# Cross attention with a running maximum over four key sets instead of four partial outputs joined per batch

### Which function is being tuned?

```python
def _L0_xattn_ref(encoder_hc, decoder_hq, w_sim, b_sim, W_qv, b_qv):
    import jax, jax.numpy as jnp
    import numpy as np
    B, L_ENC, L_DEC, D = (16, 128, 128, 256)
    d = encoder_hc.shape[-1]
    w1, w2, w3 = (w_sim[:d], w_sim[d:2 * d], w_sim[2 * d:])
    Sim = (encoder_hc @ w1)[:, :, None] + (decoder_hq @ w2)[:, None, :] + jnp.einsum('bid,bjd->bij', encoder_hc * w3, decoder_hq) + b_sim[0]
    A = jax.nn.softmax(Sim, axis=2)
    hq_hat = jnp.einsum('bij,bjd->bid', A, decoder_hq)
    Batt = jax.nn.softmax(jnp.max(Sim, axis=2), axis=1)
    hc_bar = jnp.einsum('bi,bid->bd', Batt, encoder_hc)[:, None, :]
    hc_hat = jnp.broadcast_to(hc_bar, encoder_hc.shape)
    feats = jnp.concatenate([encoder_hc, hq_hat, encoder_hc * hq_hat, encoder_hc * hc_hat], axis=-1)
    hcq = feats @ W_qv + b_qv
    return hcq

```

### Which lines change?

The maximum of a set is combined with that of the sets before it, so `negmax` is a running one. ScalarE takes `alpha`, the exponential of the old less the new maximum, one number per query. VectorE scales the sum and the output so far by `alpha` and adds the new set's, straight from `pO`; after the last set it divides by the sum. The per-batch `join` and the partial outputs are gone.

```diff
@@ -200,12 +200,11 @@
         negmax = m.sb("negmax", [P, B * IT * CS])
         maxes = m.sb("maxes", [P, B * IT * CS])
         sums = m.sb("sums", [P, B * IT * CS])
-        part, wn = g.part, g.wn
-        below, w8, wl = (m.sb(n, [P, IT, CS]) for n in ("below", "w8", "wl"))
-        total, rtotal = m.sb("total", [P, IT]), m.sb("rtotal", [P, IT])
+        alpha = m.sb("alpha", [P, B * IT * CS])
+        total, rtotal = m.sb("total", [P, B * IT]), m.sb("rtotal", [P, B * IT])
         names = ("q_raw_ok", "qh_ok", "ql_ok", "scored", "maxed", "neg_ok", "exp_ok", "turned", "pth_ok", "ptl_ok",
-                 "multiplied", "part_ok", "cNh_ok", "cNl_ok", "below_ok", "w8_ok",
-                 "join", "ew1_ok")
+                 "multiplied", "part_ok", "cNh_ok", "cNl_ok", "alpha_ok",
+                 "total_ok", "recip_ok", "hq_ok", "ew1_ok")
         s = {n: m.sem(n) for n in names}
         s["cTh_ok"], s["cTl_ok"], T_in, N_in = g.cTh_ok, g.cTl_ok, g.T_in, g.N_in
         PRO = 11
@@ -329,9 +328,10 @@
                         col = (b + st // CS) * (IT * CS) + (it * CS + st % CS)
                         act.activation(prob[st % 2][:, it, :], pS[:, it, :], ACT.Exp, bias=negmax[:, bass.ds(col, 1)],
                                        accum_out=sums[:, bass.ds(col, 1)]).then_inc(s["exp_ok"], 1)
-                    if k == SLOTS + 6:
-                        wait_at(act, s["below_ok"], b, 1, 1)
-                        act.activation(w8[:, :, :], below[:, :, :], ACT.Exp).then_inc(s["w8_ok"], 1)
+                        if st % CS:
+
+                            act.activation(alpha[:, bass.ds(col, 1)], negmax[:, bass.ds(col - 1, 1)], ACT.Exp,
+                                           bias=negmax[:, bass.ds(col, 1)], scale=-1.0).then_inc(s["alpha_ok"], 1)
 
                 high_of_q(0, 0)
                 passes(slot)(act)
@@ -383,38 +383,32 @@
                     dve.tensor_tensor(q[1][:, :, :], q_raw[:, :, :], q[0][:, :, :].bitcast(F32),
                                       ALU.subtract).then_inc(s["ql_ok"], 1)
 
-                def join(b, part_no):
-
-
-                    def link(ins, step):
-                        ins.then_inc(s["join"], 1)
-                        wait_at(dve, s["join"], b, JOIN, step)
-                    cols = bass.ds(b * (IT * CS), IT * CS)
-                    if part_no == -2:
-                        top = g.rowmax[:, bass.ds(b * IT, IT)]
-                        mx = maxes[:, cols].rearrange("p (t c) -> p t c", c=CS)
-                        link(dve.tensor_reduce(top, mx, AX.X, ALU.max), 1)
-                        dve.tensor_tensor(below[:, :, :], mx, top.unsqueeze(2).broadcast_to([P, IT, CS]),
-                                          ALU.subtract).then_inc(s["below_ok"], 1)
-                    elif part_no == -1:
-                        wait_at(dve, s["w8_ok"], b, 1, 1)
-                        link(dve.tensor_tensor(wl[:, :, :], w8[:, :, :],
-                                               sums[:, cols].rearrange("p (t c) -> p t c", c=CS), ALU.mult), 2)
-                        link(dve.tensor_reduce(total[:, :], wl[:, :, :], AX.X, ALU.add), 3)
-                        link(dve.reciprocal(rtotal[:, :], total[:, :]), 4)
-                        link(dve.tensor_tensor(wn[:, :, :], w8[:, :, :],
-                                               rtotal[:, :].unsqueeze(2).broadcast_to([P, IT, CS]), ALU.mult), 5)
-                    else:
-                        c = part_no
-                        for it in range(IT):
-                            acc = g.hq[:, b * IT + it, :]
-                            if c == 0:
-                                ins = dve.tensor_scalar(acc, part[:, it, c, :], wn[:, it, c:c + 1], None, ALU.mult)
-                            else:
-                                ins = dve.scalar_tensor_tensor(out=acc, in0=part[:, it, c, :], scalar=wn[:, it, c:c + 1],
-                                                               in1=acc, op0=ALU.mult, op1=ALU.add)
-                        link(ins, 6 + c)
-                JOIN = 5 + CS
+                def take_part(b, n):
+
+                    bb, st, it = b + n // (IT * CS), n // 2 % CS, n % 2
+                    col = bass.ds(bb * (IT * CS) + (it * CS + st), 1)
+                    row = bass.ds(bb * IT + it, 1)
+                    acc = g.hq[:, row, :].rearrange("p a d -> p (a d)")
+                    wait_at(dve, s["multiplied"], b, SLOTS, 2 * n + 2)
+                    if st == 0:
+                        dve.tensor_copy(total[:, row], sums[:, col]).then_inc(s["total_ok"], 1)
+                        dve.tensor_copy(acc, pO[it][:, 0:D]).then_inc(s["part_ok"], 1)
+                        return
+                    done = n // (IT * CS) * IT * (CS - 1)
+                    wait_at(dve, s["alpha_ok"], b, IT * (CS - 1), done + (st - 1) * IT + it + 1)
+                    wait_at(dve, s["total_ok"], b, SLOTS // 2, n - 1)
+                    dve.scalar_tensor_tensor(out=total[:, row], in0=total[:, row], scalar=alpha[:, col], in1=sums[:, col],
+                                             op0=ALU.mult, op1=ALU.add).then_inc(s["total_ok"], 1)
+                    wait_at(dve, s["part_ok"], b, SLOTS // 2, n - 1)
+                    dve.scalar_tensor_tensor(out=acc, in0=acc, scalar=alpha[:, col], in1=pO[it][:, 0:D],
+                                             op0=ALU.mult, op1=ALU.add).then_inc(s["part_ok"], 1)
+                    if st == CS - 1:
+                        dve.tensor_scalar(g.rowmax[:, row], negmax[:, col], -1.0, None, ALU.mult)
+                        wait_at(dve, s["total_ok"], b, SLOTS // 2, n + 1)
+                        dve.reciprocal(rtotal[:, row], total[:, row]).then_inc(s["recip_ok"], 1)
+                        wait_at(dve, s["recip_ok"], b, IT, it + 1)
+                        wait_at(dve, s["part_ok"], b, SLOTS // 2, n + 1)
+                        dve.tensor_scalar(acc, acc, rtotal[:, row], None, ALU.mult).then_inc(s["hq_ok"], 1)
 
                 def slot(b, k, last_batch):
                     if k == SLOTS and not last_batch:
@@ -426,12 +420,6 @@
                         wait_at(dve, s["pth_ok"], b, SLOTS, u + 1)
                         dve.tensor_tensor(pt[u % 2][1][:, :, :], pT[u % 2][:, :, :], pt[u % 2][0][:, :, :].bitcast(F32),
                                           ALU.subtract).then_inc(s["ptl_ok"], 1)
-                    if k == SLOTS + 7:
-                        join(b, -1)
-                        if not last_batch:
-                            join(b, 0)
-                    if k > SLOTS + 7 and not last_batch:
-                        join(b, k - (SLOTS + 7))
                     if k >= 2 and k % 2 == 0 and not (last_batch and k - 2 >= SLOTS):
                         n = (k - 2) // 2
                         st, it = n // 2, n % 2
@@ -490,7 +478,7 @@
         names = ("wmh_ok", "wml_ok", "rm_ok", "rmall_ok", "below_ok", "wx_ok", "wxall_ok", "chain",
                  "wnorm_ok", "hc_done", "hcT_ok", "turned", "hqTh_ok", "hqTl_ok", "eTh_ok", "eTl_ok", "eh_raw_ok",
                  "ehh_ok", "ehl_ok", "w14_raw_ok", "w14h_ok", "w14l_ok", "mixed", "x1_ok", "half_ok", "stats_ok",
-                 "mv_ok", "var_ok", "rstd_ok", "n2_ok", "n2_turned", "joined", "nTh_ok", "nTl_ok")
+                 "mv_ok", "var_ok", "rstd_ok", "n2_ok", "n2_turned", "nTh_ok", "nTl_ok")
         s = {n: m.sem(n) for n in names}
 
         with nc.Block() as block:
@@ -578,7 +566,6 @@
                             mm = pe.matmul(pC[:, kt * B + b:kt * B + b + 1], g.e[:, t, kt * P:(kt + 1) * P],
                                            wnorm[:, t:t + 1], start=it == 0, stop=it == IT - 1)
                 mm.then_inc(s["hc_done"], 1)
-                pe.wait_ge(s["joined"], CS)
                 turn(g.hq, B - 1, s["turned"])
                 for b in range(B):
                     for it in range(IT):
@@ -622,25 +609,11 @@
                 dve.scalar_tensor_tensor(out=rm[:, :], in0=g.rowmax[:, :], scalar=g.bsim[:, 0:1], in1=g.ew1[:, :],
                                          op0=ALU.add, op1=ALU.add).then_inc(s["rm_ok"], 1)
 
-                def join(c):
-
-                    if c:
-                        dve.wait_ge(s["joined"], c)
-                    for it in range(IT):
-                        acc = g.hq[:, (B - 1) * IT + it, :]
-                        if c == 0:
-                            ins = dve.tensor_scalar(acc, g.part[:, it, c, :], g.wn[:, it, c:c + 1], None, ALU.mult)
-                        else:
-                            ins = dve.scalar_tensor_tensor(out=acc, in0=g.part[:, it, c, :], scalar=g.wn[:, it, c:c + 1],
-                                                           in1=acc, op0=ALU.mult, op1=ALU.add)
-                    ins.then_inc(s["joined"], 1)
-                join(0)
                 dve.wait_ge(s["rmall_ok"], 1)
                 pairs = lambda a: a[:, :].rearrange("p (b t) -> p b t", t=IT)
```

(19 more changed lines are left out.)

### Where does the old version spend its time?

One profiled execution on the slowest core, in us unless ns is written; L12 is line 12 of the kernel. 1 busy time (PEld: TensorE's weight loads), 2 busy tenths in 40 slices (PEclk: granted clock), 3 DMA queues, 4 the chain that ended last, 5 costly groups with the idle time before them and its releaser, 6 DMA issues. The chain is left out here.

```text
span 737.9 us, 12360 instructions
## 1 busy us (share of the span) xinstructions
PE 612.5 (83%) x4078; PEld 535.0 (73%) x4078; DVE 468.6 (63%) x1101; ACT 388.4 (53%) x752; POOL 358.5 (49%) x280
## 2 busy tenths in 40 slices
PE   3799988988998856749899999996697699899970
PEld 1598967876897756738678888875694598799960
DVE  5746485577558436752489999998458588433333
ACT  3466644654663513222489999987314406166620
POOL 2677655674775323322244455533175274235545
PEclk9899999999999985969999999999898999999995
DMA  8253432241537870002111111201334012436435
GB/s 295 71 214 120 202 135 114 114 155 72 223 118 179 100 109 21 1 8 85 58 37 37 36 36 36 78 1 58 121 146 171 1 58 92 149 97 227 157 112 149
DMA packets 28870, 77.34 MB, mean 105 GB/s; under 512 B 3776, under 2 KB 15744, under 8 KB 23968
## 3 DMA queue, kind: packets, MB, share of 16 engines
q1 hardware_dynamic: 27296, 72.66, 30.9%
q0 software_dynamic: 1536, 4.20, 2.1%
HBM read 60.92 MB, written 15.93 MB: 104 GB/s over the span
## 5 line engine op out<-in xcount | busy, mean ns | idle before, releaser
L352 POOL TENSOR_TENSOR cross_cNl<-sets_rawN,cross_cNh 128x1024 fp32r<-128x1024 f32 x32 | 77.2, 2414 | 48.0 <-ACT cross_cNh L303 47.6
L427 DVE TENSOR_TENSOR cross_ptl<-cross_pT,cross_pth 128x512 fp32r<-128x512 f32 x64 | 44.1, 690 | 85.8 <-ACT cross_pth L317 85.6
L345 POOL TENSOR_TENSOR sets_cTl<-sets_rawT,sets_cTh 128x1024 fp32r<-128x1024 f32 x30 | 72.8, 2427 | 48.1 <-ACT sets_cTh L296 47.7
L77 PE MATMUL cross_pO<-cross_cNh,cross_pth 128*128 128x256 f32 x256 | 79.1, 309 | 11.4 <-DVE cross_ptl L427 11.4
L1001 POOL TENSOR_SCALAR all_lent<-all_lent,heads_recip 128x256 f32<-128x256 f32 x90 | 46.2, 527 | 79.9 <-DVE heads_recip L1040 79.9
L330 ACT ACTIVATE cross_prob<-cross_pS,cross_negmax 128x1024 f32<-128x1024 f32 x32 | 35.7, 1115 | 85.0 <-DVE cross_negmax L442 83.3
L79 PE MATMUL cross_pO<-cross_cNh,cross_ptl 128*128 128x256 f32 x256 | 73.6, 288 | 0.0
L78 PE MATMUL cross_pO<-cross_cNl,cross_pth 128*128 128x256 f32 x256 | 73.6, 287 | 0.0
L954 ACT ACTIVATE all_lent<-all_lent,heads_negmax 128x256 f32<-128x256 f32 x128 | 63.2, 498 | 0.1
L77 PEld LDWEIGHTS cross_pO<-cross_cNh,cross_pth 128*128 128x128 f32 x256 | 49.6, 194 | 14.7 <-DVE cross_ptl L427 13.1
L77 PE MATMUL cross_pS<-sets_cTh,cross_qh 128*128 128x512 f32 x128 | 53.4, 417 | 5.8 <-DVE cross_ql L383 5.8
(11 more groups left out here) (300 smaller groups left out, 1998.9 us busy)
## 6 DMA issues: line engine op xcount, KB each, us to landing
sets_rawT<-ctxT SPq DMA_DIRECT2D x16, 1024.0 KB, 6.6
sets_rawN<-ctxN SPq DMA_DIRECT2D x16, 1024.0 KB, 4.9
bias_table<-cr_table SPq DMA_DIRECT2D x1, 4096.0 KB, 47.0
at_room<-fc SPq DMA_DIRECT2D x8, 512.0 KB, 4.0
exp_down_raw<-fc SPq DMA_DIRECT2D x8, 512.0 KB, 5.1
heads_bias<-bias_table SPq DMA_DIRECT2D x8, 384.0 KB, 3.3
places<-out_zeros SPq DMA_DIRECT2D x8, 320.0 KB, 8.3
all_x<-Wqk SPq DMA_DIRECT2D x8, 256.0 KB, 3.2
```

What stands on the lines that cost most here:

```text
L77: pe.matmul(out, lhs[0], rhs[0], start=start, stop=False)
L345: pool.tensor_tensor(cT[i][1][:, :, cols], rawT[i][:, :, cols], cT[i][0][:, :, cols].bitcast(F32), ALU.subtract).then_inc(s["cTl_ok"], 1)
L352: pool.tensor_tensor(cN[i][1][:, rows, :], rawN[i][:, rows, :], cN[i][0][:, rows, :].bitcast(F32), ALU.subtract).then_inc(s["cNl_ok"], 1)
L427: dve.tensor_tensor(pt[u % 2][1][:, :, :], pT[u % 2][:, :, :], pt[u % 2][0][:, :, :].bitcast(F32), ALU.subtract).then_inc(s["ptl_ok"], 1)
```

### How long did it take before?

| | before |
|---|---|
| time, median of 3 | 741.62 us |
| profiled execution: span (own time not listed apart) | 737.9 us |
| TensorE matmul busy | 612.5 us (83%) |
| VectorE busy | 468.6 us (63%) |
| ScalarE busy | 388.4 us (53%) |
| GpSimd busy | 358.5 us (49%) |
| stage_cross, its slots | from about 32 to 269 us |
| stage_mix begins | 272.7 us |

### What was predicted before the run?

TensorE was taken to bound the stage; 741.6 us, less 19 for the joins, less 1 in the stage after, plus 27 for the new wait for GpSimd, gave 748 us, with a range from 720 to 758 us.

### Faster or slower?

Change in run time: +0.63%.

The changed kernel takes 746.76 us (median of 7 runs, 744.45 to 749.03), the kernel before 741.79 us in the same comparison (7 runs, 741.48 to 744.09). The ratio is 1.0063, with a 95% interval of 1.0046 to 1.008: slower by about 5 us. The span of the profiled execution, a run of 744.45 us, is 742.7 us, and that of before 737.9 us.

What follows compares the result with a forecast made beforehand.

Steps and rivals of the forecast that it cites:

- The joins, forecast at 19 us: In the stage bound by TensorE, before the bias table's transfer is issued: taking the per-batch joins out saves 19 us.
- The third join is covered: At the stage's end: the join after the table's issue at 225.3 us is mostly hidden by that transfer, 47 us long.
- The wait for GpSimd, forecast at 27 us: Two-input negation in three of four sets: waits for GpSimd's instruction, pairs take 8.1 us in place of 6.5, adding 27 us.
- The sum's addition waits for nothing: Addition to the running total on VectorE: has two SBUF inputs, but comes when GpSimd is between instructions; no cost added.
- 1 us in the stage after: In the stage behind the one with the joins: taking the joins out saves 1 us there.
- The strongest way to the other side: One-element instruction doesn't wait for GpSimd, or its phase settles in the gap: 20 us saved, 721 us; chance of faster 0.40.

### Why was the prediction right?

**The main cause.** The running maximum reads two SBUF tensors, and in that form it waits for GpSimd's instruction to end: 1.70 us on average in the loop, where the negation before took 0.15 us. It stands at the head of the chain that feeds TensorE. With this one instruction given one tensor input and a scalar operand, and nothing else changed, the kernel took 728.25 us in place of 746.76 us, and its maxima 0.21 us each. That 18.5 us is more than the 17.2 us that the joins cost (the kernel before without them took 725.15 us in place of 742.39 us), and 3 us more were paid for the rest of the new work. The forecast was 748 us for these reasons, and 746.76 us was measured. How close it came is partly luck: two terms of the sum were too large, with opposite signs, and one was missing. The stated range, 720 to 758 us, held both directions, with 0.56 for slower against 0.40 for faster.

**The joins, forecast at 19 us.** Step: two joins of 9.6 us end before the table's transfer is issued, and what is saved later is covered by that transfer. Taking them out of the kernel before moved the issue from 225.3 to 208.5 us, 16.8 us, and the time by 17.2 us, so the estimate was 2 us high. The price of the first join was right: its batch period is 62.8 us with it and 53.2 us without, 9.6 us. The second join was taken to cost as much, but its period, 61.3 and 53.2 us, gives 8.1 us, and the first batch, which has no join, came out 1.1 us longer without them (52.5 and 51.4 us). Why the two joins differ stays open. Nor is a join VectorE work alone: an instruction of the first one with two SBUF inputs over 8 elements took 2.22 us under a GpSimd instruction, and 0.17 us with GpSimd idle, and behind it the granted clock was 0.74 for 5 us, where it was 1.00 without joins.

**The third join is covered.** Step: it comes after the table's transfer has been issued, and the stage ends with that transfer. Right. Whatever the pace, the next stage began 45 to 48 us behind the issue of the table, in all six kernels that were run: TensorE's idle time ahead of it was 5.0 us before, 9.1 us after, 12.9 us with the one-input maximum and 13.9 us without joins.

**The wait for GpSimd, forecast at 27 us.** Step: a two-input instruction on one element waits as one on eight does, the chain has 1 us of slack, and a pair of set and tile takes 8.1 us in place of 6.5, for 20 pairs up to the table's issue (20 times 1.6 is 32 us, where the prediction's sum has 31), less a few that slip in. The mechanism held. So did the account that the delayed maximum delays GpSimd's next instructions too: in two pairs in a row it came up 0.14 and 0.04 us after the start of a GpSimd instruction, and ended with it. The size was high: pairs took 7.8 us and not 8.1, and the first set of each batch, still negated with one input, let the pipeline catch up (a pair of 6.1 us, from 140.89 to 146.96 us). Two of the six maxima of a batch slipped through with 0.40 us. Per batch the form costs 6.1 us (60.8 us from batch to batch, and 54.7 us with the one-input maximum), 15.9 us up to the issue of the table, and 18.5 us between the medians. Both big terms were too large, by 2 and by 8.5 us in opposite directions, and the part not priced, below, added 3 us: minus 17.2, plus 3.1, plus 18.5 is plus 4.4 us, where plus 7 was forecast. These three are the steps between four kernels measured, so their sum is the difference of the first and the last (746.76 less 742.39 us) and proves nothing more; in the first comparison that difference was 5.0 us.

**The sum's addition waits for nothing.** Step: it has two SBUF inputs as well, but comes while GpSimd is between instructions. Right: 0.21 us in the loop, and with one input in its place the kernel stayed at 746.13 us. Behind the loop one addition did meet a GpSimd instruction, and took 1.94 us.

**What was not priced.** The last scaling of the output runs over 256 elements of SBUF and takes 2.17 us in the loop, 0.35 us where GpSimd is idle; in the trace it ends 0.14 us behind GpSimd's instruction. The next low parts and the next maximum stand behind it, and the pairs in which it falls take 7.4 and 7.5 us even with the one-input maximum. The kernel with the one-input maximum has this scaling, the small exponentials and the additions, which the kernel before without joins hasn't, and takes 728.25 us against 725.15 us. How the 3 us divide among them was not tried.

**1 us in the stage after.** Step: the last batch's join, which runs there, costs 1 us. No run shows it. From that stage's start to the end of the span the six kernels take 465.2 to 468.4 us: 465.2 us before, 467.5 us after, 468.4 us in the kernel before with its negation given two inputs, which keeps this join, and 468.4 us in the kernel before without joins. So the 2.3 us between before and after can't be put down to the join; the profiled execution of the kernel before has a span of 737.9 us, shorter than those of 13 other executions of the same kernel (739.2 to 742.2 us). TensorE waits for 7.2 us at the start of that stage, against 7.3 us before, for the weights of the other softmax, which pass through GpSimd; of the four parts of the join that were taken out, two had run before these weights were ready and two behind.

**The strongest way to the other side**, that one element per partition doesn't wait or that the phase settles in the gap, named 721 us. It didn't happen. The kernel with the one-input maximum shows what it would have given: 728 us.

On the wait itself the Trainium skill's page "SBUF — State Buffer", section "Who interferes with whom", says that a VectorE instruction with two SBUF inputs contends with a GpSimd instruction that reads SBUF, and that one with at most one SBUF input, outside the modes that use both ports, doesn't. The traces agree: 2.26 us with two inputs, and 0.21 us with one and a scalar operand, both on one element and both under a GpSimd subtraction of SBUF tensors. The same section counts `tensor_scalar` among the operations that can enter such a mode. The scaling over 256 elements, at 2.17 us under a GpSimd instruction and 0.35 us without, fits that, though no trace shows the mode; the same operation over one element, at 0.15 to 0.21 us, didn't wait.

### What carries over to other kernels?

Before replacing a rare long piece of VectorE work by a short one in every tile, look at which inputs the short one reads and what GpSimd does at that moment: 0.2 us of work cost 2.3 us. A per-partition value belongs in a scalar operand rather than in a second tensor input; here this was a change of one instruction, with the same arithmetic, and made the reform 14 us faster than the kernel before instead of 5 us slower. And when an instruction waits for an engine that itself waits for that instruction's results, reckon with the bad phase for most of its calls (four of six here), not with an average over phases. The work that is replaced deserves the same look: the joins had such instructions too, and whether a join with one-input instructions would have been the better change was not tried.

### What did the runs show of the hardware that was not expected?

A wait for GpSimd can lock in step. With GpSimd's instructions at 2.4 us, the two-input maximum came up 0.14 and 0.04 us after one had begun, in neighbouring pairs, and in the loop four of a batch's six waited for nearly a whole one (2.25 to 2.40 us). Their mean of 1.70 us, less the 0.16 us that the instruction takes without a wait, is 1.54 us; a meeting at random would give at most half of 2.4 us on average (an estimate from the length of GpSimd's instructions). In the kernel before with two-input negations the same instruction took 0.16 us during a join and 2.35 us behind it.

Where a join held TensorE up, the granted clock fell as well. In the kernel before TensorE was busy for 2.67 us of the 5 us up to 120 us, and the granted clock was 0.92 there and 0.74 in the next 5 us, so at the lower level (1.2 GHz) for a part of them; from 165 to 170 us, in the second join, it was 0.70. In the kernel before without joins and in the kernel after it was 1.00 in all three stretches.
